# The roots of an output norm spread over the partitions by DMA instead of by TensorE, and the last head's root applied behind its output product

**Profile.** One profiled execution on the slowest core, in us unless ns is written; L12 is line 12 of the kernel. 1 busy time (PEld: TensorE's weight loads), 2 busy tenths in 40 slices (PEclk: granted clock), 3 DMA queues, 4 the chain that ended last, 5 costly groups with the idle time before them and its releaser, 6 DMA issues. The chain is left out here.

```text
span 501.4 us, 22601 instructions; the slowest of 8 cores (495.5 to 501.4 us)
## 1 busy us (share of the span) xinstructions
PE 459.2 (92%) x9310; PEld 352.1 (70%) x9310; DVE 386.0 (77%) x908; ACT 334.8 (67%) x689; POOL 335.7 (67%) x474
## 2 busy tenths in 40 slices
PE   6877888899999999999999999999999999998995
PEld 3566776676767676767676767676767676776774
DVE  5786737989898889888988898889888988653211
ACT  3754664787878787878787877787778777325130
POOL 2148985777878786868696878687869686652001
PEclk9978988999999999999999999999999999999997
DMA  8910001010101010101010101010101000000001
GB/s 247 326 59 2 3 0 39 9 39 9 42 8 39 10 39 8 41 10 39 10 39 9 40 9 39 9 39 10 40 9 39 10 3 9 3 8 1 4 1 42
DMA packets 6436, 16.83 MB, mean 34 GB/s; under 512 B 960, under 2 KB 3136, under 8 KB 5824
## 3 DMA queue, kind: packets, MB, share of 16 engines
q1 hardware_dynamic: 6336, 15.39, 9.8%
HBM read 14.86 MB, written 0.52 MB: 31 GB/s over the span
## 5 line engine op out<-in xcount | busy, mean ns | idle before, releaser
L1461 POOL TENSOR_TENSOR G<-G 128x256 f32<-128x256 f32 (+2 forms) x96 | 73.3, 764 | 67.6 <-PE bank L443 43.4
L1134 DVE SCALAR_TENSOR_TENSOR acc<-bank,smalls,acc 128x510 f32<-128x510 f32 x144 | 106.6, 740 | 8.1 <-ACT acc L821 6.4
L1170 DVE TENSOR_TENSOR KQ<-KQ,G 128x512 f32<-128x512 f32 (+1 forms) x112 | 75.1, 671 | 25.1 <-PE bank L452 12.0
L443 PE MATMUL bank<-KQ,KL 128*64 128x64 f32 x1280 | 55.8, 229 | 14.4 <-POOL KL L1469 13.0
L1469 POOL TENSOR_TENSOR KL<-KL,G 128x256 f32<-128x256 f32 x96 | 62.9, 655 | 6.6 <-PE bank L452 5.6
L889 ACT ACTIVATE M<-bank 128x256 f32<-128x256 f32 x80 | 30.2, 378 | 49.9 <-PE bank L474 44.0
L443 PEld LDWEIGHTS bank<-KQ,KL 128*64 128x64 f32 x1280 | 45.1, 138 | 25.1 <-issue 23.1
L821 ACT ACTIVATE acc<-bank,smalls 128x512 f32<-128x512 f32 x48 | 33.0, 687 | 27.1 <-PE bank L377 26.7
L375 PE MATMUL bank<-xh,whi 128*128 128x512 f32 x96 | 47.1, 491 | 3.3 <-POOL wlo L1505 1.6
L1492 POOL TENSOR_TENSOR mb<-cst,b2n 128x128 f32<-128x128 f32 x96 | 42.4, 460 | 11.3 <-DVE b2n L1157 11.3
L1479 POOL TENSOR_TENSOR osq<-osq,qsq 128x512 f32<-128x512 f32 x16 | 20.5, 1284 | 41.1 <-ACT osq L954 41.1
(11 more groups left out here) (166 smaller groups left out, 1182.5 us busy)
## 6 DMA issues: line engine op xcount, KB each, us to landing
wraw<-wh_dram SPq DMA_DIRECT2D x16, 448.0 KB, 3.3
wo<-wo_dram SPq DMA_DIRECT2D x1, 2048.0 KB, 19.5
slots<-wup_dram SPq DMA_DIRECT2D x1, 1024.0 KB, 9.0
slots<-wgt_dram SPq DMA_DIRECT2D x1, 1024.0 KB, 12.3
wdn_in<-wdn_dram SPq DMA_DIRECT2D x1, 1024.0 KB, 14.4
wgb<-wgb_dram SPq DMA_DIRECT2D x16, 64.0 KB, 1.8
xt<-x_dram SPq DMA_DIRECT2D x1, 512.0 KB, 3.7
out_dram<-xt SPq DMA_DIRECT2D x2, 256.0 KB, 2.1
```

Of the source, the lines that this page charges most:

```text
L443: last = mm(bnk[rows, c * H:(c + 1) * H].rearrange("p (k n h) -> p k n h", k=2, h=h), left[:, t0:t0 + H], right, start=True, stop=True)
L1134: STT(a, s, smalls[:, u.h, c0 + 3 - j:c0 + 4 - j], a, ALU.mult, ALU.add).then_inc(S[f"cv{j}_{n}"], 1)
L1170: TT2(o, o, g, ALU.mult).then_inc(S[f"kq{2 * h}"], 1)
L1461: GT(G[2 * h][:, :].unsqueeze(2), g2[:, :, 0, :], g2[:, :, 1, :], ALU.mult)
```

**Timings so far.**

| | before |
|---|---|
| time, median of 3 runs | 504.38 us |
| the profiled execution's own time | 503.24 us |
| its span on the slowest core | 501.4 us |
| spans of the 8 cores | 495.5 to 501.4 us |
| PE (TensorE matmul) busy | 459.2 us, 92% |
| DVE (VectorE) busy | 386.0 us, 77% |
| ACT (ScalarE) busy | 334.8 us, 67% |
| POOL (GpSimd) busy | 335.7 us, 67% |

**Computes.**

```python
def step(S, inp):
    qt, kt, vt, gt, bt = inp
    S = S * gt[..., None]
    pred = jnp.einsum('bhk,bhkv->bhv', kt, S)
    delta = (vt - pred) * bt[..., None]
    S = S + kt[..., None] * delta[:, :, None, :]
    o = jnp.einsum('bhk,bhkv->bhv', qt, S)
    return (S, o)
...
g2 = (hidden_states @ Wga @ Wgb).reshape(Bn, Tn, H, DV).astype(jnp.float32)
normed = o * jax.lax.rsqrt(jnp.mean(o * o, -1, keepdims=True) + EPS) * norm_w
o = normed * jax.nn.sigmoid(g2)
o = o.reshape(Bn, Tn, H * DV).astype(hidden_states.dtype)
return o @ Wo
...
x = x + _L0_attn_ref(xn, ...) + _L0_ffn_ref(xn, ...)
```

**Modification.**

- `spread` and its bank use are gone. SyncE writes the 128x4 roots of a head to a row of device memory in token order, waits for the landing, and reads the row back into all 128 partitions as RB (128x512).
- `scale_out` reads RB instead of the bank, with a stride of four elements, and stands at the end of the step, ahead of the raw gating of the next head, instead of behind level 4. In the drain it stands behind level 16.
- `output` waits for `st_ok` of the head before, no more for `og_ok`.
- The last head has no spread and no scaling. Its output product is taken from the raw gated output into two banks of its own (`last_out`), ahead of its norm product. There the tokens lie on the partitions, and VectorE multiplies by the root as a factor of each row while it adds to the residual.
- The half head that was kept for the place behind the last norm product moves ahead of it.

```diff
-                   "m64": 1, "u0": 1, "x": 1, "u1": 1, "o": 1, "st": 1}
+                   "m64": 1, "u0": 1, "x": 1, "u1": 1, "o": 2}
...
+            def send_norms(u):
+                now(sp, u, "rr_ok")
+                sp.dma_start(norms_d[u.h].rearrange("(t c) -> t c", c=NC), rr[:, :]).then_inc(S["rr_out"], 16)
+                sp.wait_ge(S["rr_out"], u.dma)
+                before(sp, u, "og_ok")
+                sp.dma_start(RB[:, :], norms_d[u.h:u.h + 1, :].to_broadcast([P, TOK])).then_inc(S["rb_in"], 16)
...
             for h in range(HEADS):
                 if h + 2 < HEADS:
                     load_w(Unit(h + 2))
+                if h > 1:
+                    send_norms(Unit(h - 2))
                 load_wgb(Unit(h))
+            send_norms(Unit(HEADS - 2))
...
             def output(u, p):
                 now(pe, u, "u1_ok", "q64_ok", "aq_ok")
-                before(pe, u, "og_ok")
+                before(pe, u, "st_ok")
...
-            def spread(u):
-                now(pe, u, "rr_ok")
-                for c in range(NC):
-                    last = mm(bS[:, c * P:(c + 1) * P], rr[:, c:c + 1].to_broadcast([P, P]), const(K_ID, P),
-                              start=True, stop=True)
-                last.then_inc(S["rb_mm"], 1)
...
                     if d and h == 2:
                         out_norms(d)
-                    if d and h == 4:
-                        spread(d)
...
+            def last_out(u):
+                now(pe, u, "og_raw", "wo_ok", "ax_ok", "q64_ok", "k64_ok")
+                for c in range(NC):
+                    last = mm(out_cols(last_bank, c), OGr[:, c * P:(c + 1) * P], wo[:, u.h, :],
+                              start=(c % 2 == 0), stop=(c % 2 == 1))
+                    if c % 2 == 1:
+                        last.then_inc(S["last_mm"], 1)
...
             output(b, 1)
             outputs(INVERSE_OUTPUTS, "o")
+            last_out(b)
             out_norms(b)
-            outputs(INVERSE_OUTPUTS, "st")
-            spread(b)
-            for part in range(2):
-                head_out(b, part)
...
             def scale_out(u):
-                now(ve, u, "rb_mm", "og_raw")
-                TT2(OG[:, u.h, :], OGr[:, :], bS[:, :], ALU.mult).then_inc(S["og_ok"], 1)
+                now(ve, u, "og_raw")
+                ve.wait_ge(S["rb_in"], u.dma)
+                TT2(OG[:, u.h, :].rearrange("p (c t) -> p c t", c=NC), OGr[:, :].rearrange("p (c t) -> p c t", c=NC),
+                    RB[:, :].rearrange("p (t c) -> p c t", c=NC), ALU.mult).then_inc(S["og_ok"], 1)
...
-                    if h == 4 and d:
-                        scale_out(d)
...
+                if d:
+                    scale_out(d)
                 if b:
                     gate_out(b)
...
-                if h == 4:
+                if h == 16:
                     scale_out(d)
             cross(b, 1)
             gate_out(b)
             out_norms(b)
-            scale_out(b)
             for i in range(2):
                 ve.wait_ge(S["heads_mm"], i + 1)
                 TT2(xt[:, 2 * i:2 * i + 2, :], out_bank[i][:, :].rearrange("p (c n) -> p c n", c=2),
-                    xt[:, 2 * i:2 * i + 2, :], ALU.add).then_inc(S["out_ok"], 1)
+                    xt[:, 2 * i:2 * i + 2, :], ALU.add).then_inc(S["heads_ok"], 1)
+            now(ve, b, "rr_ok")
+            for i in range(2):
+                ve.wait_ge(S["last_mm"], i + 1)
+                ve.wait_ge(S["heads_ok"], i + 1)
+                for c in (2 * i, 2 * i + 1):
+                    last = STT(xt[:, c, :], last_bank[i][:, (c % 2) * HID:(c % 2 + 1) * HID], rr[:, c:c + 1], xt[:, c, :],
+                               ALU.mult, ALU.add)
+                last.then_inc(S["out_ok"], 1)
...
             def scales(u):
                 now(gp, u, "st_ok")
-                before(gp, u, "rb_mm")
+                if u.h > 0:
+                    gp.wait_ge(S["rr_out"], u.dma - 16)
                 GT(rr[:, :], st[:, :], const(K_NHALF, NC), ALU.pow).then_inc(S["rr_ok"], 1)
```

More of the change, by code:

```diff
@@ L91, in constants, with build @@
     return c
-def build(nc, x_d, wh_d, wgb_d, sm_d, wfg_d, wb_d, wo_d, nw_d, wup_d, wgt_d, wdn_d, const_d, out_d):
+def build(nc, x_d, wh_d, wgb_d, sm_d, wfg_d, wb_d, wo_d, nw_d, wup_d, wgt_d, wdn_d, const_d, out_d, norms_d):
     ctx = ExitStack()
@@ L191, in build @@
         rr = sb("rr", [P, NC])
+        RB = sb("RB", [P, TOK])
         bX, bY, bG, bA, bB, bT, bS, bM = [bank(f"bank{i}") for i in range(8)]
@@ L197, in build @@
         out_bank = (bX, bY)
+        last_bank = (bA, bB)
         level_bank = {1: bB, 2: bA, 4: bB, 8: bA, 16: bB, 32: bA}
@@ L206, in build @@
                    "m32_mm", "t32_mm", "m64_mm", "t64_mm", "u0_mm", "x_mm", "u1_mm", "o_mm", "st_mm",
-                   "rb_mm", "gg_mm"],
+                   "gg_mm"],
             "ACT": ["tap_k", "tap_q", "tap_v", "g_read", "g_exp", "g_ln", "g_ready", "silu_k", "silu_q", "silu_v",
@@ L228, in build @@
         PER_CORE = {
-            "PE": ["xT_mm", "f_mm", "ga_mm", "beta_mm", "down_mm", "heads_mm"],
+            "PE": ["xT_mm", "f_mm", "ga_mm", "beta_mm", "down_mm", "heads_mm", "last_mm"],
             "ACT": ["xT_ok", "xh_ok", "fh_ok", "ga_ok", "beta_exp"],
-            "DVE": ["bn_ok", "mv_ok", "xn_ok", "beta_1", "beta_ok", "xl_ok", "fl_ok", "res_ok", "out_ok"],
+            "DVE": ["bn_ok", "mv_ok", "xn_ok", "beta_1", "beta_ok", "xl_ok", "fl_ok", "res_ok", "heads_ok", "out_ok"],
             "POOL": ["rstd_e", "rstd_ok"],
         }
-        ONCE = ["const_in", "x_in", "gates_in", "up_in", "gate_in", "down_in", "wout_in", "w_in", "wgb_in", "out_done",
+        ONCE = ["const_in", "x_in", "gates_in", "up_in", "gate_in", "down_in", "wout_in", "w_in", "wgb_in", "out_done", "rr_out", "rb_in",
                 "wsum_up", "wsum_gate", "wsum_down", "wsum_mm", "scales_ok", "decay_ok", "zeros_ok",
@@ L716, in head_out @@
                     last = mm(out_cols(out_bank, c), OG[:, u.h, c * P:(c + 1) * P], wo[:, u.h, :],
-                              start=(u.h == 0 and c % 2 == 0), stop=(u.h == HEADS - 1 and c % 2 == 1))
-                if u.h == HEADS - 1:
+                              start=(u.h == 0 and c % 2 == 0), stop=(u.h == HEADS - 2 and c % 2 == 1))
+                if u.h == HEADS - 2:
                     last.then_inc(S["heads_mm"], 1)
+            def last_out(u):
[5 more added lines that the diff above has]
+                        last.then_inc(S["last_mm"], 1)
             half_heads = iter([(Unit(h), part) for hs in (range(3), *([h] for h in range(3, HEADS - 1)))
@@ L1670 @@
     out = nc.dram_tensor("out_dram", (P, NC, HID), F32, kind="ExternalOutput").ap()
-    build(nc, *args, out)
+    norms = nc.dram_tensor("norms_dram", (HEADS, TOK), F32, kind="Internal").ap()
+    build(nc, *args, out, norms)
     maps = [{f"{n}_dram": np.ascontiguousarray(xg[c]) if n == "x" else a for n, a in arrays.items()}
```

**After the run.** New time over old: 1.0381, so slower.

The kernel became slower: 525.25 us, the median of 4 runs (520.86 to 537.97), beside 504.56 us for the kernel before on the same chip. The ratio is 1.0381, with a 95% interval of 1.0338 to 1.0424, so about 19 us more. Ratios leave out executions in which one die of the chip is over 1% longer than the other at a lower clock, or which lie over 1.5% above the fastest of their kernel (537.97 us here). The profiled execution took 522.24 us. Its cores differ by 20 us (500.5 to 520.1), where those of the kernel before lay within 6.

What follows compares the result with a forecast made beforehand. The prediction took TensorE to set the pace, with VectorE nearly full. Dropping the spread product saves 12 us less 2, the tail 3.3: 13 us in sum, so 491.0 us, range 485.5 to 497.0.

Steps and rivals of the forecast that it cites:

- the one on the DMAs: Once per head, two DMAs take the root to all partitions; they have most of a step, with no time term given.
- The sum: Whole kernel: 10 us from the steps and drain plus 3.3 us at the end, 13 us won.
- The time per step won by dropping the spread product: Per head on TensorE: 0.6 to 0.9 us of the spread's 1.16 us won; 15 x 0.8 = 12 us.
- The deduction of 2 us: Over fourteen steps and the drain: VectorE, also nearly full, takes 2 us back from the 12 us.
- The scaling at the end of the step: On VectorE: about 0.7 us leaves mid-step and falls into its 0.88 us wait before the raw output gate.
- the rival of the prediction: Step-end scaling delays next head's raw gate and first masks by 0.7 us: 6.5 us more, 511 us; slower 0.04.
- The tail: After the last head's root: only four row-factor additions remain, last addition ends near 495.6 instead of 498.9, 3.3 us won.
- at 90% or more of every slice to the end: TensorE sets the pace, at 90% or more of every slice from the span's second quarter to the end.
- The four row-factor additions: At the end of the kernel, behind the last root: put at 1.7 us together.
- The range: Time of the whole kernel: 485.5 to 497.0 us around 491.0 us.
- the 4% for slower: Whole kernel: chance 0.04 of becoming slower, beside 0.94 for faster and 0.02 for within 0.2%.

**Why the prediction was wrong.**

**The main cause: the two new DMAs per head hold up TensorE's own instructions.** With neither of them the changed kernel took 495.67 us, with the write of the roots alone 506.06, with write and read 525.25: 10 and 18 us, together 29 by the ratios to the kernel before (0.9813, 1.002, 1.0381). The kernel before, with nothing changed but the two DMAs added and their result unread, took 516.39 to 536.37 us beside 505.23.

TensorE runs an unrolled program of 18,364 recorded matmuls and weight loads here; the instruction queue brings 74 packets of 16 KB in the span, one for about 250 of them, and of the 80 pauses of over 0.6 us on the eight cores 77 end 1.1 to 1.6 us after the end of such a packet. With the write in the kernel some of these packets take longer: 22 took over 1.8 us with the write alone, 29 with write and read, none with neither. In one case behind a read of 256 KB the packet started as the read ended, 9.3 us after the last, and a group of 32 small matmuls stood still after the 18th for 4.35 us. Such pauses make 16.2 us per core in the changed kernel and 1.2 us in the kernel before. The granted clock is at half, 1.2 GHz, for 38 us per core between 100 and 460 us, and never there in the kernel before. An estimate from these counts: against the changed kernel with neither transfer there are 9.2 us more of pauses and 29.5 us more at half clock, which gives away at most half of that, so at most 24 us together, where the mean span of the cores in these executions grew by 18 us (492.3 to 510.7). The time counts the slowest core, which has more of both. How an instruction packet comes to wait, for a DMA engine or for memory, no trace here shows.

The Trainium skill, "Runtime: NRT & Kernel Launch", section "Instruction fetch mechanics", says that the sequencer fetches the next block of 16 KiB over its own DMA queue and that the cost of a block boundary is mostly hidden. The size agrees with the trace; the cost agrees for the kernel before (no instruction packet over 1.63 us, pauses 1.2 us per core) and not for the kernel with the new transfers (up to 3.29 us, 16.2 us per core).

**The step that failed** was the one on the DMAs: it held that they "have most of a step for their way", and gave them no term in the sum. That is a statement on when the roots are needed, and it was true: VectorE never waited for the roots that were read back. What it left out is whom the transfer meets on its way. The sum had 0 us for the two transfers where they cost 29. Without them the time, 495.67 us, lies inside the predicted range, with 9 us won where the sum has 13.

**The time per step won by dropping the spread product** (said: 0.8 us of its 1.16 us) was sized about right where nothing disturbs. Steps, counted from one root on GpSimd to the next, took 24.7 us before and 23.8 us in the undisturbed steps after, 0.9 us less. What failed is the summing over 15 steps to 12 us, or 10 after a deduction. With the product put back as unread work into the kernel with neither DMA, the time rose from 495.67 to 503.65 us: 8 us. The rest went to pauses of the same kind. Without the product TensorE presumably comes to its dense small matmuls earlier, and even with no new transfer it pauses 7.0 us per core and spends 8.5 us at half clock; with the product back, 1.5 and 0.0. The deduction of 2 us that the prediction made was for a nearly full VectorE; the pauses and the clock were what the trace shows in its place.

**The scaling at the end of the step** (said: it falls into VectorE's wait of 0.88 us, at 0.7 us) takes 1.25 us, longer than the wait (0.67 us before, when it read a bank and not the strided RB). It did no visible harm: with neither DMA and the product in place, the kernel with it took 0.998 of the time before (0.9956 to 1.0004), the new tail included. For the same reason the rival of the prediction, a scaling that delays each step by 0.7 us and leads to 511 us, is not what happened; that the time rose as it said was for another cause.

**The tail** (said: 3.3 us won) came out in its order, a little better than in the sum: the root begins 4.1 us after the last squaring, where 4.8 was said and 2.8 was the time before. TensorE is not at 90% or more of every slice to the end, as was said (two of the last four have 8 and 5 tenths), but no term of the sum rests on that. Timeline of the slowest core after the change:

```profile
510.81 0.60 ACT L961 ACTIVATE osq<-bank 128x512 f32<-128x512 f32 x1 [1.70 <-PE bank L559]
...
512.34 1.89 PE L728 MATMUL bank<-wo,OGr 128*128 128x256 f32 x8
...
514.16 0.44 PE L575 MATMUL bank<-cst,osq 128*32 128x4 f32 x32
...
514.76 1.28 DVE L1451 TENSOR_TENSOR xt<-bank,xt 128x512 f32<-128x512 f32 x2
514.92 1.02 POOL L1517 TENSOR_TENSOR rr<-st,cst 128x4 f32<-128x4 f32 x1 [2.16 <-DVE st L1250]
515.97 1.66 DVE L1458 SCALAR_TENSOR_TENSOR xt<-bank,rr,xt 128x256 f32<-128x256 f32 x4
```

The four row-factor additions took 1.66 us, as estimated from the length of one such operation (1.7). From the last squaring on ScalarE to the end of the span it is 520.1 - 510.8 = 9.3 us. Before, it was 501.4 - 487.8 = 13.6 us on the profiled core, but 495.5 - 484.6 = 10.9 us on a core whose clock had not fallen there: its eight spread matmuls took 1.16 us, where those of the profiled core took 2.08. So the tail is worth 4.3 us on a core whose clock had fallen before the change, and 1.6 us against one whose clock had not. The prediction noted the fallen clock in its rows, but did not say that the saving hung on it.

**The range** of 485.5 to 497.0 us, and the 4% for slower, had room for errors in the sizes of what the change touches in the program, and none for what a transfer does to engines that take no part in it.

**What to carry to other kernels.**

A DMA whose result is needed only much later is not free: in a long unrolled program with dense small instructions, look at where the instruction packets of the busiest engine lie in the trace and which new transfer would run beside or ahead of them. An idle time put down to "issue" inside a group of like instructions that has no wait is the sign; it costs first the pause and then the clock. If a fast engine is bound by its own stream of instructions in some stretch, work taken out of that stretch gives back less than its duration: here 8 us of 15 x 0.9 = 13.5 (0.9 us is what an undisturbed step became shorter).

**What the runs showed of the hardware that was not expected.**

- A write of only 2 KB per head, 128 packets of 16 bytes, cost 10 us over 15 heads. In the run with the write alone 22 instruction packets took over 1.8 us (up to 3.1); with neither DMA none did, the longest being 1.49 us. Yet the pauses grew only from 7.0 to 8.2 us per core; the time at half clock doubled, from 8.5 to 16.6. Whether the small packets or their landing slows them was not tried apart.
- A read of one 2 KB row into 128 partitions cost 13 us more over 15 heads than a read of 128 rows with the same bytes and packets (1.0381 against 1.0121 of before), though its long packets were hardly more in number (136 against 131 over 1 us). The one row had also just been written, which the other rows had not.
- After an instruction packet had landed, TensorE went on 1.2 us later (landed at 328.1 us, on at 329.3 in the changed kernel; landed at 241.35, on at 242.54 with the write alone). Of all 80 pauses of over 0.6 us in the changed kernel, 77 end 1.1 to 1.6 us after the end of such a packet.
- With a pause of 4.35 us the clock fell, and it was at 0.50 for all of the next 10 us although TensorE was busy again from 329.3 us on. The Trainium skill, "TensorE: Matmul & The Clock Gate", section "What's actually happening", describes a clock that activity releases and idleness halves. Two levels, 1.0 and 0.5, are what this trace shows as well, and the fall lies in the stretch with the pause (0.91 for 320 to 330 us).
